# Edge network of a graph layer: second layer in plain fp32, additions over the gathered rows in SBUF, first layer on 64 array rows

### Which function is being tuned?

```python
h = relu(layernorm(x))
polarity = clip(edge_attr[:, 0:1], 0, 1)
e = relu(edge_attr[:, 1:] @ W_e1.T + b_e1) @ W_e2.T + b_e2
edge_emb = (e * (polarity + 0.01)) @ W_le.T + b_le
msg = relu(h[src] + edge_emb)
aggr = segment_sum(msg, dst)
u = (h + aggr) @ W_g1.T + b_g1
out = x + relu(layernorm(u) * ln_g + ln_b) @ W_g2.T + b_g2
```

### What does the change do?

Six things change together.

- The second layer uses one form: both halves of the hidden features stay fp32 in `hf`, and each tile has two fp32 matmuls. The three fp32r matmuls on the first half and VectorE's `hidden_low` are gone.
- The first layer holds 256 edges on partitions 0 to 63 and 256 others on 64 to 127. Each half is multiplied on 64 rows of the array, with high times high, low weight times high input, and high weight times low input; the two halves write to different banks. The bias comes in ScalarE's activation.
- `raw`, `rhi` and `rlo` have half the columns, and the raw loads half the bytes.
- `total` writes its sum over the gathered rows in `hx` in SBUF, no longer in the PSUM bank.
- `message_high` and `message_low` read from there, one instruction of 1024 columns a unit in place of two of 512, and run one iteration later. `mhl` has three buffers.
- `segment`, window and node work run two iterations later (BACK = 2). A gather buffer is free once the low messages of its unit are made; a PSUM bank is free for its seed once `total` has read it.

```diff
+        pair = ctx.enter_context(nc.psum_tensor("pair", [P, 2, 512], F32))
+        bank = [pair[:, 0, :], pair[:, 1, :]]
+        bank += [ctx.enter_context(nc.psum_tensor(f"bank{i}", [P, 512], F32)) for i in range(2, 8)]
...
-                eng.tensor_copy(w1r[0:F, 0, :], w1[0:F, :])
-                eng.tensor_copy(w1r[F:P, 1, :], w1[F:P, :])
-                eng.tensor_copy(w1r[0:1, 1, :], btmp[0:1, :])
-                link(eng, eng.tensor_copy(btmr[32:33, :], btmp[32:33, :]))
-                yield
-                eng.tensor_tensor(w1r[F:P, 0, :], w1[F:P, :], w1r[F:P, 1, :].bitcast(F32), ALU.subtract)
-                eng.tensor_tensor(w1r[32:33, 1, :], btmp[32:33, :], btmr[32:33, :].bitcast(F32),
-                                  ALU.subtract).then_inc(s_wt, 1)
+                eng.wait_ge(s_m, 5)
+                link(eng, eng.tensor_copy(w1r[:, 0, :], w1[:, :]))
+                yield
+                eng.tensor_tensor(w1r[:, 1, :], w1[:, :], w1r[:, 0, :].bitcast(F32), ALU.subtract).then_inc(s_wt, 1)
...
-            return raw[:, (u // 2) % NR, 512 * (u % 2):512 * (u % 2) + 512]
+            return raw[:, (u // 2) % NR, 256 * (u % 2):256 * (u % 2) + 256]
...
-                eng.wait_ge(r_l1, 2 * (u - NM) + 2)
+                eng.wait_ge(r_l1, u - NM + 1)
             eng.copy(rhi[:, u % NM, :], part(u)).then_inc(r_rh, 1)
 
         def raw_low(eng, u):
             loaded(eng, u)
             eng.wait_ge(r_rh, u + 1)
-            eng.tensor_tensor(rlo[F:P, u % NM, :], part(u)[F:P], rhi[F:P, u % NM, :].bitcast(F32),
+            eng.tensor_tensor(rlo[:, u % NM, :], part(u), rhi[:, u % NM, :].bitcast(F32),
...
+                def feature(k):
+                    return pair[:, :, D * k:D * k + D]
+
+                def halves(tile):
+                    return tile.rearrange("p (h n) -> p h n", h=2)
...
-                        if u >= NX and u % NW == 0:
-                            eng.wait_ge(r_t, 2 * (u + NW - 1 - NX) + 2)
+                        if u >= NX:
+                            eng.wait_ge(r_ml, u - NX + 1)
...
-                        eng.wait_ge(r_l1, 2 * u + 1)
-                        eng.activation(hh[:, u % 2, :], LA[0][:, :], ACT.Relu).then_inc(r_hh, 1)
-                        eng.wait_ge(r_l1, 2 * u + 2)
-                        eng.activation(hf[:, u % 2, :], LA[1][:, :], ACT.Relu).then_inc(r_hf, 1)
+                        eng.wait_ge(r_l1, u + 1)
+                        for k in range(2):
+                            eng.activation(halves(hf[:, u % 2, k, :]), feature(k), ACT.Relu, bias=b1[:, k:k + 1]).then_inc(r_hf, 1)
 
                     def seed(u):
-                        eng.wait_ge(r_ml, 2 * (u - 2) + 2)
                         for q in range(2):
+                            eng.wait_ge(r_t, 2 * (u - 2) + q + 1)
                             eng.copy(LB[(2 * u + q) % 4][:, :].rearrange("p (j n) -> p j n", j=2),
                                      c2[:, :].rearrange("p (a n) -> p a n", a=1).broadcast_to([P, 2, D])).then_inc(r_sd, 1)
 
-                    def message_high(u, q):
-                        if u >= 2:
-                            eng.wait_ge(r_sg, u - 1)
-                        eng.wait_ge(r_t, 2 * u + q + 1)
-                        eng.activation(mh[:, u % 2, 2 * q:2 * q + 2, :],
-                                       LB[(2 * u + q) % 4][:, :].rearrange("p (j n) -> p j n", j=2),
-                                       ACT.Relu).then_inc(r_mh, 1)
+                    def message_high(u):
+                        if u >= 3:
+                            eng.wait_ge(r_sg, u - 2)
+                        eng.wait_ge(r_t, 2 * u + 2)
+                        eng.activation(mh[:, u % 3, :, :], hx[:, u % NX, :, :], ACT.Relu).then_inc(r_mh, 1)
...
-                    for u in range(UNITS):
-                        t = TILE_AFTER.get(u // GU - 1)
-                        if u % GU == 6 and t is not None:
+                    for u in range(UNITS + BACK):
+                        w = u - BACK
+                        t = TILE_AFTER.get(w // GU - 1)
+                        if w % GU == 6 and t is not None:
                             lift(t)
                         if u + 2 < UNITS:
                             hidden_high(u + 2)
-                        message_high(u, 0)
-                        message_high(u, 1)
-                        if u % GU == 0 and u >= GU:
-                            window_out(u // GU - 1)
-                        if u % GU == 4 and t is not None:
+                        if 1 <= u <= UNITS:
+                            message_high(u - 1)
...
-                    def hidden_low(u):
-                        if u >= 2:
-                            eng.wait_ge(r_l2, 2 * (u - 2) + 2)
-                        eng.wait_ge(r_hh, u + 1)
-                        eng.scalar_tensor_tensor(out=hl[:, u % 2, :], in0=LA[0][:, :], scalar=0.0,
-                                                 in1=hh[:, u % 2, :].bitcast(F32),
-                                                 op0=ALU.max, op1=ALU.subtract).then_inc(r_hl, 1)
-
                     def onehot(u):
...
-                            last = eng.scalar_tensor_tensor(out=b, in0=b, scalar=gt[:, t:t + 1],
-                                                            in1=hx[:, u % NX, 2 * q + j, :],
+                            x = hx[:, u % NX, 2 * q + j, :]
+                            last = eng.scalar_tensor_tensor(out=x, in0=b, scalar=gt[:, t:t + 1], in1=x,
                                                             op0=ALU.mult, op1=ALU.add)
                         last.then_inc(r_t, 1)
 
                     def message_low(u):
-                        if u >= 2:
-                            eng.wait_ge(r_sg, u - 1)
-                        for q in range(2):
-                            eng.wait_ge(r_mh, 2 * u + q + 1)
-                            eng.scalar_tensor_tensor(out=ml[:, u % 2, 2 * q:2 * q + 2, :],
-                                                     in0=LB[(2 * u + q) % 4][:, :].rearrange("p (j n) -> p j n", j=2),
-                                                     scalar=0.0,
-                                                     in1=mh[:, u % 2, 2 * q:2 * q + 2, :].bitcast(F32),
-                                                     op0=ALU.max, op1=ALU.subtract).then_inc(r_ml, 1)
...
-                    onehot(0)
-                    for u in range(UNITS):
-                        t = TILE_AFTER.get(u // GU - 1)
+                    for u in range(UNITS + BACK):
+                        w = u - BACK
+                        t = TILE_AFTER.get(w // GU - 1)
+                        if w % GU == 5 and t is not None:
+                            norm(t)
+                        if u < UNITS:
+                            total(u, 0)
+                            total(u, 1)
+                        if w % GU == 4 and t is not None:
+                            stats(t)
                         if u + 3 < UNITS:
                             raw_low(eng, u + 3)
-                        if u + 1 < UNITS:
-                            onehot(u + 1)
-                        if u % GU == 4 and t is not None:
-                            stats(t)
-                        if u % GU == 5 and t is not None:
-                            norm(t)
-                        total(u, 0)
-                        if u % GU == 4 and t is not None:
+                        if w % GU == 4 and t is not None:
                             moments(t)
-                        total(u, 1)
-                        if u + 2 < UNITS:
-                            hidden_low(u + 2)
-                        if u % GU == 0 and u // GU - 2 in TILE_AFTER:
-                            finish(TILE_AFTER[u // GU - 2])
-                        message_low(u)
-                        if u % GU == 0 and u >= GU:
-                            window_join(u // GU - 1)
-                        if u % GU == 4 and t is not None:
+                        if w % GU == 0 and w // GU - 2 in TILE_AFTER:
+                            finish(TILE_AFTER[w // GU - 2])
+                        if w % GU == 2 and w >= GU:
+                            window_add(w // GU - 1)
+                        if 1 <= u <= UNITS:
+                            message_low(u - 1)
+                            onehot(u - 1)
...
-                            eng.wait_ge(r_one, 1)
                             eng.wait_ge(s_wt, 1)
+                        if u >= 1:
+                            eng.wait_ge(r_hf, 2 * u)
                         for k in range(2):
-                            if u >= 1:
-                                eng.wait_ge(r_hf if k else r_hl, u)
-                            eng.matmul(LA[k][:, :], w1r[:, 0, k * P:k * P + P], rhi[:, u % NM, :], start=True, stop=False)
-                            eng.matmul(LA[k][:, :], w1r[:, 1, k * P:k * P + P], rlo[:, u % NM, :],
```

(143 more changed lines are left out.)

12 lines of the change are left out of this document (removed).

### What does the profiler show before the change?

One profiled execution on the slowest core, in us unless ns is written; L12 is line 12 of the kernel. 1 busy time (PEld: TensorE's weight loads), 2 busy tenths in 40 slices (PEclk: granted clock), 3 DMA queues, 4 the chain that ended last, 5 costly groups with the idle time before them and its releaser, 6 DMA issues.

```text
span 2217.6 us, 38948 instructions
## 1 busy us (share of the span) xinstructions
PE 2171.0 (98%) x12104; PEld 1914.9 (86%) x12104; DVE 2093.8 (94%) x4152; ACT 1596.8 (72%) x3112; POOL 1682.8 (76%) x1679
## 2 busy tenths in 40 slices
PE   4999999999999999999999999999999999999997
PEld 3888888888888888888888888888888888888886
DVE  7999999999999999999999999999999999999996
ACT  7577777777777777777777777777777777777774
POOL 6777777777777777777777777777777777777773
PEclk8999999999999999999999999999999999999998
DMA  9554555555555555554545555455455545554552
GB/s 317 168 152 146 153 161 154 158 152 155 160 159 152 156 158 156 152 162 152 157 150 152 162 157 151 152 164 155 151 154 161 158 151 152 155 165 150 155 158 69
DMA packets 136360, 349.31 MB, mean 158 GB/s; under 512 B 32018, under 2 KB 58324, under 8 KB 136148
## 3 DMA queue, kind: packets, MB, share of 16 engines
q0 software_dynamic: 77376, 211.39, 32.3%
q1 hardware_dynamic: 58772, 135.37, 18.7%
HBM read 333.82 MB, written 12.82 MB: 156 GB/s over the span
## 4 chain that ended last, share of the span: by engine, by line
PE 72%; POOL 14%; issue 8%; DVE 4%; DMA 1%; ACT 1%; DVEq 0%; POOLq 0%; SPq 0%; ACTq 0%
PE bank L856 23%; POOL hx L585 13%; PE bank L872 12%; PE bank L850 6%; PE bank L852 6%; PE bank L854 6%; PE bank L828 6%; PE bank L829 6%; PE bank L903 2%; PE bank L889 2%; DVE bank L694 1%; POOL x_sba L374 1%; DVE mhl L704 1%; DMA hx<-gather_table,sidx 1%; DVE rlo L430 1%
## 5 line engine op out<-in xcount | busy, mean ns | idle before, releaser
L585 POOL DMA_INDIRECT hx<-gather_table,sidx x1612 | 1644.3, 1020 | 494.5 <-issue 475.1
L856 PE MATMUL bank<-wc,hf 128*128 128x256 f32 x3224 | 957.8, 378 | 0.0
L694 DVE SCALAR_TENSOR_TENSOR bank<-bank,gt,hx 128x256 f32<-128x256 f32 x1612 | 678.6, 482 | 30.7 <-DMA hx<-gather_table,sidx 19.2
L850 PE MATMUL bank<-wcr,hh 128*128 128x256 f32 x1612 | 706.7, 438 | 0.0
L602 ACT COPY bank<-c 128x512 f32<-128x512 f32 x802 | 444.8, 587 | 189.4 <-DVE mhl L704 189.4
L704 DVE SCALAR_TENSOR_TENSOR mhl<-bank,mhl 128x512 fp32r<-128x512 f32 x806 | 516.9, 682 | 19.3 <-ACT mhl L609 15.2
L595 ACT ACTIVATE hh<-bank 128x512 fp32r<-128x512 f32 x403 | 240.8, 597 | 353.7 <-PE bank L829 351.9
L856 PEld LDWEIGHTS bank<-wc,hf 128*128 128x128 f32 x3224 | 492.0, 188 | 0.0
L609 ACT ACTIVATE mhl<-bank 128x512 fp32r<-128x512 f32 x806 | 452.7, 607 | 48.8 <-DVE bank L694 46.4
L852 PE MATMUL bank<-wcr,hh 128*128 128x256 f32 x1612 | 452.1, 280 | 0.0
L854 PE MATMUL bank<-wcr,hl 128*128 128x256 f32 x1612 | 450.4, 279 | 0.0
(11 more groups left out here) (103 smaller groups left out, 1229.1 us busy)
## 6 DMA issues: line engine op xcount, KB each, us to landing
raw<-in_attr_m SPq DMA_DIRECT2D x202, 512.0 KB, 3.6
hx<-gather_table,sidx POOLq DMA_INDIRECT x1612, 2.9
x_sba<-in_x SPq DMA_DIRECT2D x12, 512.0 KB, 8.9
gather_table<-x_sba SPq DMA_DIRECT2D x12, 512.0 KB, 7.9
xt<-in_x SPq DMA_DIRECT2D x48, 128.0 KB
out<-xt SPq DMA_DIRECT2D x48, 128.0 KB
dst_i<-in_dst_m SPq DMA_DIRECT2D x1, 805.5 KB
sidx<-in_src_m SPq DMA_DIRECT2D x1, 805.5 KB
```

Of the source, the lines that this page charges most:

```text
L585: eng.indirect_dma_start(out=hx[:, u % NX, j, :], out_offset=None, in_=tables, in_offset=bass.IndirectOffsetOnAxis(ap=sidx[:, t:t + 1], ax ...
L694: last = eng.scalar_tensor_tensor(out=b, in0=b, scalar=gt[:, t:t + 1], in1=hx[:, u % NX, 2 * q + j, :], op0=ALU.mult, op1=ALU.add)
L850: eng.matmul(o, hh[:, u % 2, e0:e0 + P], wcr[:, 0, :], start=False, stop=False, skip_group_check=seeded)
L856: last = eng.matmul(o, hf[:, u % 2, e0:e0 + P], wc[:, 1, :], start=False, stop=(j == 1), skip_group_check=seeded)
```

### What were the times without the change?

| | before |
|---|---|
| median of 3 runs | 2219.59 us (2216.6 to 2222.12) |
| profiled execution, its own time | 2219.34 us |
| span in the profile | 2217.6 us |
| TensorE matmul busy | 2171.0 us (98%) |
| TensorE weight loads busy | 1914.9 us (86%) |
| VectorE busy | 2093.8 us (94%) |
| ScalarE busy | 1596.8 us (72%) |
| GpSimd busy | 1682.8 us (76%) |
| granted TensorE clock, mean | 0.993 |

### What did the forecast say?

TensorE was taken as the bound: 0.40 us a unit more for the second layer, 0.14 less for the first, net 0.26 times 403 units, 105 us on 2219.6, giving 2325 us, range 2265 to 2440.

### Did it help?

New time over old: 1.084, so slower.

The changed kernel takes 2405.8 us (median of 8 runs, 2403.17 to 2406.22); the kernel before 2218.84 us (median of 8 runs, 2216.09 to 2222.12). The ratio is 1.084 (95% interval 1.0828 to 1.0852), 187 us slower.

A forecast was written before the change was run, and what follows sets the result against it.

The forecast's parts named there:

- TensorE bounds the kernel, relief of VectorE does not shorten it: Unit loop: TensorE, busy for all but 0.57 of 300 us, sets the end; work taken from VectorE and ScalarE does not.
- The feared way to a faster kernel: TensorE loop: pairs overlap fully and hidden VectorE stalls of 0.25 us a unit vanish, about 2205 us; chance of faster 0.07.
- The fp32 second layer costs 0.10 us more a tile, 0.40 a unit: Second layer on TensorE: two fp32 matmuls take 0.88 us a tile against 0.78 seen, 0.40 us more a unit.
- The two halves of the array run as pairs: First layer: twelve 64-row passes run as six paired steps of 0.12 us, 0.72 us in place of 0.91.
- Changes of row grouping and pairing lose about 0.05 us, so the first layer becomes 0.14 us quicker: First layer: 0.19 us gained by pairs, less 0.05 for weight loads and two grouping changes, 0.14 us less a unit.
- The gathers fit as well: GpSimd's gathers, busy 231.40 of 300 us before, were expected to fit beside TensorE's work after the change.

### Why the time came out as it did, and what the prediction had right and wrong

**The main cause: more TensorE time per unit, on an engine that was already full.** TensorE is busy for all but 0.57 us of a 300 us stretch before and for all of it after, at a granted clock of 1.00. With the second layer alone turned to two fp32 matmuls a tile, the kernel took 2333.1 us against 2216.7: 116 us. With the first layer alone on 64 array rows it took 2275.4 against 2214.0: 61 us. Together they are 178 of the 187 us. With the first layer put back in the changed kernel it took 2341.0 us, 8 us over the run with the fp32 second layer alone; these 8 us go with the moved totals and messages, and nearly close the sum. (Both single changes, as the full one, also take VectorE's subtraction out, which lets the loop start 7 us sooner. That gain is in each of the two terms and only once in the 187, so the sum is good to some 10 us.)

**"TensorE bounds the kernel, relief of VectorE does not shorten it": right.** VectorE's busy time fell from 286.8 to 209.1 us in 300, ScalarE's from 217.1 to 189.9, and the kernel was slower by the TensorE terms. There is one exception of 7 us: at the start of the loop TensorE waited 6.40 us, once, for VectorE's low part of the hidden features, and without it the loop begins at 53.3 us in place of 60.8. The feared way to a faster kernel, VectorE hiding 0.25 us of stalls in each unit, did not show: with the second layer in fp32 alone VectorE lost the same work, and the first layer and the one-hot sum took as long as before (0.912 and 0.928 us from load to load, against 0.914 and 0.924).

**"The fp32 second layer costs 0.10 us more a tile, 0.40 a unit": right in mechanism, too large.** A 256-column fp32 matmul has two passes and takes 0.43 us in the chain, an fp32r one 0.12. Three fp32r and one fp32 are 0.785 us (3.14 a unit), two fp32 are 0.865 (3.46 a unit). The term is 0.32 by the chain and 116 / 403 = 0.29 by the measured time, which includes the 7 us gained at the start of the loop. The prediction compared 0.88, built of rounded steps of 0.22 us, with the 0.78 it had read, and not with the 0.80 built in the same way; that alone turns 0.32 into 0.40 a unit, 32 us.

**"The two halves of the array run as pairs": right.** The twelve 64-row matmuls of 256 columns fit into 0.90 us with a load start every 0.23 us for two pairs, so six pairs take 0.69 us where the four 512-column passes took 0.92. The Trainium skill, "TensorEngine Tiling (Array Packing)", section "Key Properties", says that different tiles can load weights and multiply in parallel; the trace agrees.

**"Changes of row grouping and pairing lose about 0.05 us, so the first layer becomes 0.14 us quicker": the step that failed.** The loss is 0.35 to 0.39 us a unit, and the first layer on 64 rows is 0.15 to 0.17 us slower, net. Before, a weight load starts while the matmul ahead still runs (the first layer's first load 0.33 us behind the loads of two fp32 passes that take 0.43), so it costs no time. At a change to 64-row passes the load engine stands idle for 0.33 us, and the first load starts only when the 128-row passes are about over: from the second layer's first load to the first layer's, the mean went from 3.43 us (fp32 second layer alone) to 3.74, 0.31 more. The way back: 0.90 us pass until the next 128-row load, where six pairs need 0.69, 0.21 more; and the load behind the one-hot sum follows after 0.80 us in place of 0.93, 0.13 less. That makes 0.39, and less the 0.22 that the pairs gain it is 0.17. (The chain books the same time elsewhere: the one-hot sum, with the same four matmuls, went from 0.93 to 1.12 us.) With the first layer cut in two around the one-hot sum, so that the groupings change four times a unit in place of twice, the same passes took 2547.9 us in place of 2405.8: 142 us, 0.35 us for each further change there and back, and TensorE still waits for no other engine. The Trainium skill, "TensorEngine Tiling (Array Packing)", section "Key Properties", states that changing the tiling mode drains TensorE. The load that starts only when the passes ahead are about over agrees with it, and the runs' price is 0.35 to 0.39 us for the two changes of a unit. The 0.22 us that six pairs gain over four full passes is less than that.

**The sum.** Predicted were 0.40 - 0.14 = 0.26 us a unit, 105 us, for 2325 us. It was 0.29 + 0.15 = 0.44 from the parts alone, 178 us, with 8 us for the moved messages. The one miss made the forecast 0.29 us a unit too low, the other 0.11 too high, so they partly offset each other. The direction and the bound were right by reasoning. That the measured 2405.8 us, 81 us above the forecast, lies in the stated range of 2265 to 2440 is owed to the width of the range: the first layer, forecast as a gain, was a loss.

**What the busy share of GpSimd hides.** The kernel before had a second bound close by. Its gathers:

```profile
L585 POOL DMA_INDIRECT hx<-gather_table,sidx x1612 | 1644.3, 1020 | 494.5 <-issue 475.1
```

GpSimd was 76% busy, but 1644.3 us of gathers and 475.1 us between them are 2119 us, 5.26 us a unit, where a unit took 5.29. "The gathers fit as well" came true because the unit became longer: at a mean of 1028 ns and gaps of 0.30 us the gathers of the changed kernel need 5.31 us a unit, more than the old 5.29 and less than the new 5.78. A change that shortened TensorE's unit would by these numbers have met them almost at once; no run here tried it.

**What stays open.** Why the change of row grouping takes this long, and how the 0.35 to 0.39 us divide between the way there and the way back, no run takes apart.

### What carries over to other kernels?

Where TensorE has no gap, count the passes and multiply by their step in the chain, not by a rounded one; a change that trades VectorE's work for TensorE's then loses, however full VectorE looks. A short group of row-tiled matmuls between full-array ones pays for a change of grouping twice: here a pair of changes costs 0.35 to 0.39 us, so six pairs, which save 0.22 us, are too few. Gather all row-tiled work into one long stretch, or keep it on the full array, and to price a suspected fixed cost, double it with the same work. To see how near a second engine is to the bound, add the gaps between its instructions to its busy time.

### What did the runs show of the hardware that was not expected?

Once TensorE's time per unit is short enough, the totals in SBUF and the 1024-column message pass cost time through the gathers. What was measured: with the changed kernel's second layer put back to three fp32r and one fp32 matmul (one of them reading the high part in place of the low), the kernel took 2293 to 2337 us and a gather on GpSimd 1085 ns on average in the profile of a 2328 us run; with the same second layer and first layer, but totals in PSUM and messages as before, 2275 us and 1012 ns. In the whole trace 181 of the 1612 gathers take 1.5 us or more. In the three other kernels with the totals in SBUF, where TensorE's unit is longer, it is 38 to 98 of them (48 in the changed kernel); in each of the three kernels with the totals in PSUM it is one. The timeline of the former, GpSimd and then VectorE, shows a long gather where VectorE runs the low message (L688) and the one-hot (L670), both with only SBUF operands:

```profile
1200.74 1.89 POOL L580 DMA_INDIRECT hx<-gather_table,sidx  x1 [0.30 <-issue]
1202.93 0.95 POOL L580 DMA_INDIRECT hx<-gather_table,sidx  x1 [0.30 <-issue]
1204.18 0.95 POOL L580 DMA_INDIRECT hx<-gather_table,sidx  x1 [0.30 <-issue]
```

```profile
1200.59 1.22 DVE L688 SCALAR_TENSOR_TENSOR mhl<-hx,mhl 128x1024 fp32r<-128x1024 f32 x1
1201.72 0.69 DVE L670 TENSOR_TENSOR oh<-iota,slot 128x512 fp32r<-128x512 f32 x1
1202.33 0.87 DVE L682 SCALAR_TENSOR_TENSOR hx<-bank,gt,hx 128x256 f32<-128x256 f32 x2
```

The gather that starts at 1200.74 takes 1.89 us, its neighbours 0.95. This repeats: between 600 and 1500 us, 117 of 644 gathers of this trace take over 1.3 us, all of them overlap the one-hot and 83% the low message; of the others, 8% and 25% do. In the kernel before, too, all 68 gathers over 1.3 us overlap the one-hot, but they take 1.40 us on average in place of 1.70. The Trainium skill, "SBUF — State Buffer", section "SBUF: two separate sides", says that VectorE and GpSimd share a pair of ports as an exclusive lock, which a VectorE operation with two SBUF inputs can hold against a GpSimd operation that reads SBUF. A gather reads its indices (`sidx`) from SBUF, and this trace fits that. Which of the moved parts does it was not tried, so the mechanism is argued from overlaps, and only its place, the moved totals and messages, is shown.
